# Perturbed expert weights in buffers of their own, key lowering split up, semaphore credits spread over five engines, and filler matmuls in the first batch's attention

### Which function is being tuned?

```python
def _perturb_attractive(w, scale=0.8, sparsity=0.1):
    a = jnp.abs(w); flat = a.ravel(); n = flat.shape[0]
    k = max(1, int(n * sparsity / 2))
    s = jnp.sort(flat)
    thr_bot = s[k - 1]; thr_top = s[n - k]
    tier = jnp.where(a >= thr_top, -1.0, jnp.where(a <= thr_bot, 1.0, 0.0))
    return w + scale * w * tier
...
x = x + xattn(layernorm(x), ctx, ctx, mask, WQ, bQ, WK, bK, WV, bV, Wp, bp)
h = layernorm(x)
probs = softmax((layernorm(h) * gamma + beta) @ Wr + br)   # over 8 experts
y = gelu(h @ W1[e] + b1[e]) @ W2[e] + b2[e]               # W1 256x1024, W2 1024x256, e = 0..7
out = x + sum_e probs[e] * y[e]
```

### What does the change do?

- The perturbed W1 and W2 are written into buffers that were free by then (`qs` and `kbd`, `xhT` and `qn`) and no longer over the clean weights. The raw weights are loaded again into `ind`, behind the last search step, in halves. The perturbation is cut into pieces: W1's are done in the last body, W2's and the biases' stand between the low parts of gelu in `last_expert`, which move from GpSimd to VectorE. ScalarE rounds the high halves of the weights, and does batch 7's second normalisation in place of GpSimd.
- The perturbed expert begins with batch 7, whose input and accumulator are still on the core, and then takes batches 0 to 6; batch 7's input is no longer stored and loaded again.
- In `body(3)`, `second_round` is split into four pieces (`end_first_round`, `lower_keys(0)`, `lower_keys(1)`, `start_second_round`) with the attention's VectorE work between them.
- The credits are given by all five engines, a fifth of the semaphores each, and not by GpSimd alone.
- In batch 0's attention TensorE gets additional matmuls of 128x512, into `ps_y`, whose results nobody reads: ten groups of 4 or 6, which are 56 by the diff's calls.

Not shown: the renaming of batch to place in the perturbed expert's loads and stores, and the same choice of buffers in `output`.

```diff
@@ -173,6 +171,8 @@
...
     ind = [sb(f"ind{n}", [P, WN], BF16) for n in range(4)]
+    wagain = [[ind[2 * n + h][:].bitcast(F32) for h in range(2)] for n in range(2)]
+    mag, tier = (key[:, 2 * n:2 * n + 2].rearrange("p a n -> p (a n)").bitcast(F32) for n in range(2))
     sind = sb("sind", [P, 4, FC])
...
@@ -209,6 +209,8 @@
...
     vbd = sb("vbd", [P, G, VW])
+    w1p = [qs[:].rearrange("p m s -> p (m s)"), kbd[:].rearrange("p n m h k -> p (n m h k)")]
+    w2p = [[t[:].rearrange("p c s -> p (c s)") for t in pair] for pair in (xhT, qn)]
     mx = sb("mx", [P, NT, H])
...
@@ -366,10 +368,30 @@
     with nc.Block() as credit:
+        def give(eng, share):
+            for s in signals[share::5]:
+                eng.sem_inc(s.handle, s.per)
+        @credit.sync
+        def _(sp):
+            give(sp, 0)
+        @credit.tensor
+        def _(pe):
+            give(pe, 1)
+        @credit.scalar
+        def _(act):
+            give(act, 2)
+        @credit.vector
+        def _(dve):
+            give(dve, 3)
         @credit.gpsimd
         def _(pool):
-            for s in signals:
-                pool.sem_inc(s.handle, s.per)
+            give(pool, 4)
@@ -534,47 +556,54 @@
...
-                wait(sp, o_product, i)
-                sp.dma_start(wagain[:, 0].rearrange("p (c f) -> p c f", c=DC), W1.rearrange("(c p) f -> p c f", p=P)).then_inc(ld_again[0], 16)
-                sp.dma_start(wagain[:, 1].rearrange("p (c d) -> p c d", c=FC), W2.rearrange("(c p) d -> p c d", p=P)).then_inc(ld_again[1], 16)
-            wait(sp, x2T_ready, i)
-            sp.dma_start(xt_scr[i], x2T.rearrange("p c s -> p (c s)")).then_inc(x2T_out.handle, 16)
+                wait(sp, total_ready, sum(BITS) - 1)
+                for h in range(2):
+                    sp.dma_start(wagain[0][h], W1[h * P:(h + 1) * P, :]).then_inc(ld_again[0], 16)
+                for h in range(2):
+                    sp.dma_start(wagain[1][h].rearrange("p (c d) -> p c d", d=D),
+                                 W2.rearrange("(c p) d -> p c d", p=P)[:, h * FC // 2:(h + 1) * FC // 2]).then_inc(ld_again[1], 16)
+            if not last:
+                wait(sp, x2T_ready, i)
+                sp.dma_start(xt_scr[i], x2T.rearrange("p c s -> p (c s)")).then_inc(x2T_out.handle, 16)
             wait(sp, x2_ready, i)
...
         def last_expert():
-            wait(sp, x2T_out, B - 1)
-            load_batch(0)
-            put_expert(B - 1)
+            load_batch(1)
...
-        def load_batch(b):
-            if isinstance(b, int):
+        def batch_of(q):
+            return q - 1 if not isinstance(q, int) or q else B - 1
+        def load_batch(q):
+            if isinstance(q, int):
+                wait(sp, x2T_out, B - 2)
                 wait(sp, ex[0]["x2_lo"], B - 1)
...
             else:
-                wait(sp, s["x2_lo"], b - 1)
-            sp.dma_start(x2T.rearrange("p c s -> p (c s)"), xt_scr[b]).then_inc(xt_in.handle, 16)
...
@@ -698,17 +727,25 @@
...
             s = ex[e]
-            if f == 0:
+            if f == 0 and e == 0:
                 wait(pe, s["x2_hi"], b)
                 wait(pe, s["x2_lo"], b)
+            elif f == 0 and not (isinstance(b, int) and b == 0):
+                wait(pe, s["x2_hi"], b - 1)
+                wait(pe, s["x2_lo"], b - 1)
             if f >= 2:
...
             for c in range(DC):
-                mm = three(pe, ps_l[:, f % 2, :], [w[:, c * F + f * P:c * F + (f + 1) * P] for w in w1s],
+                mm = three(pe, ps_l[:, f % 2, :], [w[:, c * F + f * P:c * F + (f + 1) * P] for w in (w1s, w1p)[e]],
                            [t[:, c, :] for t in x2s], c == 0, c == DC - 1)
             mm.then_inc(s["h_product"].handle, 1)
+        def w2_of(e, f):
+            if e == 0:
+                return [w[:, f * D:(f + 1) * D] for w in w2s]
+            return [w[2 * f // FC][:, f % (FC // 2) * D:(f % (FC // 2) + 1) * D] for w in w2p]
...
@@ -751,6 +788,18 @@
...
             return mm
+        def busy(j, count):
+            if j:
+                wait(pe, pT_ready, 0, j)
+            for n in range(count):
+                mm = pe.matmul(ps_y[:, n % 2, :], w1s[0][:, 0:P], w1s[0][:, 0:512], start=True, stop=True)
+        def busy_late(count):
+            for n in range(count):
+                pe.matmul(ps_y[:, n % 2, :], w1s[0][:, 0:P], w1s[0][:, 0:512], start=True, stop=True)
...
@@ -787,6 +836,9 @@
...
         scores(0, 1, 1)
+        pe.wait_ge(w_hi, 1)
+        wait(pe, q_lo, 1)
+        busy(0, 6)
         turn_probs(0, 0, to=ps_y)
...
@@ -794,21 +846,27 @@
...
         values(0, 0)
+        busy(1, 6)
         turn_probs(0, 1, to=ps_y)
...
         values(0, 1)
+        busy(2, 6)
         turn_probs(0, 2, to=ps_y)
...
         values(0, 2)
+        busy(3, 6)
         turn_probs(0, 3, to=ps_y)
...
         pe.wait_ge(proj_lo[3], 1)
+        wait(pe, pT_ready, 0, 4)
+        busy_late(4)
         values(0, 3)
         total(2)
+        busy_late(6)
         turn_output(0, ps_l)
...
@@ -1141,6 +1203,11 @@
...
             more_gelu(5)
+            if last:
+                wait(act, ln[1]["shift"], i)
+                for t in range(NT):
+                    act.activation(xh[1][:, t, :], x2[:, t, :], ACT.Identity, bias=shiftby[1][:, t:t + 1],
+                                   scale=rstd[1][:, t:t + 1]).then_inc(ln[1]["xhat"].handle, 1)
             more_gelu(6)
...
@@ -1155,6 +1222,14 @@
...
                 gelu(0, B - 1, f)
+                if f == 1:
+                    act.wait_ge(pw_ready, 2)
+                    for h in range(2):
+                        act.activation(w1p[0][:, h * F:(h + 1) * F], wagain[0][h], ACT.Copy).then_inc(pw_hi, 1)
+                if f == 6:
+                    act.wait_ge(pw_ready, 4)
+                    for h in range(2):
+                        act.activation(w2p[0][h], wagain[1][h], ACT.Copy).then_inc(pw_hi, 1)
...
@@ -1286,7 +1361,8 @@
...
             rsqrt(1, i)
-            normalise(1, i, x2, 0, 1, 2, 3)
+            if not last:
+                normalise(1, i, x2, 0, 1, 2, 3)
             low(5)
...
@@ -1504,7 +1577,7 @@
...
-        def second_round():
+        def end_first_round():
...
@@ -1512,21 +1585,23 @@
...
             dve.wait_ge(state_ready, NS + 6)
-            marks = 1
-            for n in range(2):
-                dve.wait_ge(key_ready, 8 + 2 * n)
-                for s in range(2):
-                    dve.tensor_scalar(ind[s][:].bitcast(U16), key[:, n, :], prefix[:, 2 * n + s:2 * n + s + 1], 65535.0,
-                                      ALU.not_equal, ALU.mult).then_inc(key_mark, 1)
-                marks += 2
-                dve.wait_ge(key_mark, marks)
-                dve.tensor_tensor(key[:, n, :], ind[0][:].bitcast(U16), key[:, 2 + n, :], ALU.max).then_inc(key_ready, 1)
-                dve.tensor_tensor(key[:, 2 + n, :], ind[1][:].bitcast(U16), key[:, 2 + n, :], ALU.max).then_inc(key_ready, 1)
+        def lower_keys(n):
+            dve.wait_ge(key_ready, 8 + 2 * n)
+            for s in range(2):
+                dve.tensor_scalar(ind[s][:].bitcast(U16), key[:, n, :], prefix[:, 2 * n + s:2 * n + s + 1], 65535.0,
+                                  ALU.not_equal, ALU.mult).then_inc(key_mark, 1)
+            dve.wait_ge(key_mark, 3 + 2 * n)
+            dve.tensor_tensor(key[:, n, :], ind[0][:].bitcast(U16), key[:, 2 + n, :], ALU.max).then_inc(key_ready, 1)
+            dve.tensor_tensor(key[:, 2 + n, :], ind[1][:].bitcast(U16), key[:, 2 + n, :], ALU.max).then_inc(key_ready, 1)
+        def start_second_round():
             for s, (sk, v) in enumerate(small):
...
                 dve.tensor_scalar(mark, skey[:, s, sk], prefix[:, 4 + s:5 + s], 65535.0, ALU.not_equal, ALU.mult).then_inc(key_mark, 1)
-                marks += 1
-                dve.wait_ge(key_mark, marks)
+                dve.wait_ge(key_mark, 6 + s)
                 dve.tensor_tensor(skey[:, s, sk], mark, halfword(bias[:, 0, v], 0), ALU.max).then_inc(key_ready, 1)
...
@@ -1665,6 +1740,63 @@
...
+        steps = [0]
+        def done_then(ins):
+            steps[0] += 1
+            ins.then_inc(tier_step, 1)
+            dve.wait_ge(tier_step, steps[0])
+        def mark_tiers(w, m, tr, s):
+            limit = thr[:].rearrange("p s two -> p (s two)").bitcast(F32)
+            done_then(dve.tensor_scalar(m.bitcast(U32), w.bitcast(U32), 0x7FFFFFFF, None, ALU.bitwise_and))
+            done_then(dve.tensor_scalar(tr, m, limit[:, s:s + 1], -2.0, ALU.is_ge, ALU.mult))
+            done_then(dve.scalar_tensor_tensor(tr, m, limit[:, s + 1:s + 2], tr, ALU.is_le, ALU.add))
+        def apply_tiers(dst, w, tr, done):
+            done_then(dve.tensor_scalar(tr, tr, -1.0, SCALE, ALU.max, ALU.mult))
+            dve.scalar_tensor_tensor(dst, tr, 1.0, w, ALU.add, ALU.mult).then_inc(done, 1)
+        def mark_weights(n, h):
+            if h == 0:
+                dve.wait_ge(ld_again[n], 32)
```

(160 more changed lines are left out.)

### What does the profiler show before the change?

One profiled execution on the slowest core, in us unless ns is written; L12 is line 12 of the kernel. 1 busy time (PEld: TensorE's weight loads), 2 busy tenths in 40 slices (PEclk: granted clock), 3 DMA queues, 4 the chain that ended last, 5 costly groups with the idle time before them and its releaser, 6 DMA issues.

```text
span 756.4 us, 15501 instructions
## 1 busy us (share of the span) xinstructions
PE 672.9 (89%) x5555; PEld 613.3 (81%) x5555; DVE 517.6 (68%) x1205; ACT 381.6 (50%) x490; POOL 272.6 (36%) x284
## 2 busy tenths in 40 slices
PE   1758869999999399999999999999929999999996
PEld 1647858899889399889889899888828888898886
DVE  2778786786798869889888777653993445443452
ACT  2445226746747255855855855645304444445442
POOL 2343461673573358367366346325700000000000
PEclk9876577998999699999999998799959999999998
DMA  4996302622722440560640550231102221122221
GB/s 148 205 197 143 55 31 83 116 51 86 136 53 79 86 84 29 142 108 30 153 93 28 129 92 29 85 112 72 41 0 84 84 83 38 58 71 83 83 56 28
DMA packets 131797, 63.62 MB, mean 84 GB/s; under 512 B 104603, under 2 KB 122021, under 8 KB 131749
## 3 DMA queue, kind: packets, MB, share of 16 engines
q1 hardware_dynamic: 121652, 60.43, 32.9%
q10 hardware_dynamic: 10096, 2.56, 1.8%
HBM read 35.69 MB, written 23.09 MB: 78 GB/s over the span
## 4 chain that ended last, share of the span: by engine, by line
PE 67%; DVE 18%; issue 5%; SPq 4%; DMA 2%; ACT 2%; ACTq 0%; POOL 0%; DVEq 0%; POOLq 0%
PE ps_m L654 7%; PE ps_l L355 7%; PE ps_y L355 7%; PE ps_y L356 7%; PE ps_y L357 7%; PE ps_l L357 6%; PE ps_l L356 6%; PE ps_m L732 4%; DVE ind L1455 4%; PE ps_s L622 4%; PE ps_s L642 3%; DVE region_b L1430 3%; PE ps_m L694 2%; PE ps_s L355 2%; PE ps_s L357 1%
## 5 line engine op out<-in xcount | busy, mean ns | idle before, releaser
L996 ACT ACTIVATE region_b<-ps_l,bias 128x512 f32<-128x512 f32 x128 | 88.0, 687 | 172.5 <-PE ps_l L357 170.5
L355 PE MATMUL ps_y<-w_hi,region_c_hi 128*128 128x256 f32 x512 | 149.0, 291 | 0.0
L356 PE MATMUL ps_y<-w_lo,region_c_hi 128*128 128x256 f32 x512 | 146.7, 286 | 0.0
L357 PE MATMUL ps_y<-w_hi,region_c_lo 128*128 128x256 f32 x512 | 145.9, 285 | 0.0
L355 PE MATMUL ps_l<-x2s_hi,w_hi 128*128 128x512 f32 x256 | 108.8, 425 | 15.4 <-DVE x2s_lo L1314 14.8
L1237 POOL TENSOR_TENSOR region_c_lo<-region_b,region_c_hi 128x512 fp32r<-128x512 f32 x64 | 94.5, 1482 | 66.6 <-ACT region_c_hi L999 66.6
L1800 DVE TENSOR_TENSOR region_c_lo<-region_b,region_c_hi 128x512 fp32r<-128x512 f32 x64 | 44.3, 693 | 96.5 <-ACT region_c_hi L999 96.5
L357 PE MATMUL ps_l<-x2s_hi,w_lo 128*128 128x512 f32 x256 | 103.1, 403 | 0.0
L356 PE MATMUL ps_l<-x2s_lo,w_hi 128*128 128x512 f32 x256 | 102.9, 402 | 0.0
L356 PEld LDWEIGHTS ps_y<-w_lo,region_c_hi 128*128 128x128 f32 x512 | 98.6, 193 | 2.1
L355 PEld LDWEIGHTS ps_y<-w_hi,region_c_hi 128*128 128x128 f32 x512 | 98.5, 192 | 2.0
(11 more groups left out here) (200 smaller groups left out, 1228.1 us busy)
## 6 DMA issues: line engine op xcount, KB each, us to landing
qs<-q_scr SPq DMA_DIRECT2D x16, 512.0 KB, 6.5
acc_scr<-acc SPq DMA_DIRECT2D x8, 514.0 KB, 5.0
acc<-acc_scr SPq DMA_DIRECT2D x8, 514.0 KB, 3.4
xa<-in_x SPq DMA_DIRECT2D x8, 512.0 KB, 5.6
q_scr<-qn_lo SPq DMA_DIRECT2D x16, 256.0 KB, 5.0
x<-in_x SPq DMA_DIRECT2D x32, 128.0 KB, 3.9
xt_scr<-region_b SPq DMA_DIRECT2D x8, 512.0 KB, 2.6
region_b<-x SPq DMA_DIRECT2D x8, 512.0 KB, 3.1
```

Of the source, the lines that this page charges most:

```text
L355: eng.matmul(out_ap, a[0], b[0], start=first, stop=False)
L356: eng.matmul(out_ap, a[0], b[1], start=False, stop=False)
L357: return eng.matmul(out_ap, a[1], b[0], start=False, stop=last)
L996: act.activation(g[:, f % 4, :], ps_l[:, f % 2, :], ACT.Gelu_apprx_tanh, bias=bias[:, e, f:f + 1]).then_inc(s["gelu"].handle, 1)
```

### What were the times without the change?

| | before |
|---|---|
| median of 3 runs | 751.48 us (751.09 to 755.43) |
| profiled execution, its own time | 758.23 us |
| its span in the trace | 756.4 us |
| TensorE matmuls busy | 672.9 us (89%) |
| VectorE busy | 517.6 us (68%) |
| ScalarE busy | 381.6 us (50%) |
| GpSimd busy | 272.6 us (36%) |
| mean granted TensorE clock | 0.914 |

### Faster or slower?

The kernel now needs 3.1% less time.

The changed kernel takes 729.08 us (726.9 to 733.87, 4 runs), beside 753.12 us of the kernel before (751.09 to 755.43, 4 runs, with the first ones). The ratio is 0.9689, with a 95% interval of 0.9629 to 0.9748: 3.1% faster, some 24 us.

A forecast was written before the change was run, and what follows sets the result against it. The prediction took TensorE to bound the kernel in nearly every stage, so its waits and clock count. Its terms summed as 751.5 - 16 - 9 - 3 + 1 = 724.5 us, giving a forecast of 724 us, range 712 to 736 us.

The forecast's parts named there:

- The gap before the perturbed expert: Before the perturbed expert: TensorE's 14.8 us wait and 2.9 us clock loss vanish, gelu may stall it; net minus 16 us.
- The turn from the first round of the search to the second: At the turn: 11.8 us wait and 3.7 us clock loss, only partly recovered as VectorE is nearly full; minus 9 us.
- The start: At kernel start: credits end when GpSimd starts at 8.09 us; spreading them should save about 3 us.
- The 56 additional matmuls: In a stretch with clock 0.53: they win by lifting the clock, lose by delaying real work; plus 1 us.
- delay of the real work: Additional matmuls lose if they delay real work, as TensorE has only a few microseconds idle between steps.

### Why was the prediction right, and where its terms were off?

The forecast was 724 us in a range of 712 to 736, from a sum of four terms, and the measured 729.1 us lies in it. **The main cause of the gain is the one that it put first: TensorE no longer waits for the perturbed weights.** The part of the change that concerns the perturbed expert, alone on the kernel before, took the time from 755.5 to 734.7 us (ratio 0.9715, interval 0.966 to 0.9771), 20.8 us beside the 24 us of the whole change. What its pieces bring one by one (the separate buffers, batch 7 first, the work moved between engines) was not tried.

- **The gap before the perturbed expert (forecast 14.8 us of wait and 2.9 us of low clock, less 1 to 3 us for stalls; minus 16 us in all).** The mechanism was right and the size nearly so. The wait of 14.8 us is gone, and the clock stayed at its upper level, where it had been 0.58 for 7 us. Expert 0 of batch 7 became 2.3 us longer (from batch 7's residual addition to TensorE's last matmul in front of the perturbed expert: 40.9 us before, 43.2 us after), 1.4 us of it waits for the gelu parts that VectorE now does. By the traces the part is worth 17.3 us, by the times 20.8 us with an interval of 17 to 26. What was not foreseen is that the perturbed expert's loop over batches also became shorter, 22.93 us a turn in place of 23.17, which makes 1.7 us of the 17.3 in its seven turns.
- **The turn from the first round of the search to the second (minus 9 us).** The mechanism was right and the size too large. In the traces the stretch around it takes 62.7 us in the mean with the key lowering in pieces and 69.1 us with it in one piece, four traces of each: 6.4 us. By the times, with the key lowering in one piece again the kernel took 735.1 us, between 3 and 6 us more than the changed kernel, which was measured in other sittings. What the term had too large is how much of VectorE's work the matmuls would cover and how much of the clock would come back. VectorE is nearly full for 20 us there (9.6 of each 10 us), and of 11.8 us of wait 6.4 are left: 2.7 for the normalised output and 3.7 for the low part of the attention output. So 5.4 us of wait went. The low clock was not gone but milder: 0.87 and 0.84 from 250 to 270 us, where before the ten us behind the wait had 0.63. In the one-piece kernel the clock was 0.50 from 250 to 260 us, where TensorE was busy for 2.45 us, and 0.73 in the next ten, where it was busy throughout. The Trainium skill, "TensorE: Matmul & The Clock Gate", section "What's actually happening", says that "the default state is throttled, and activity releases the throttle". The trace agrees.
- **The start, where five engines and not one now give the semaphores their first increments (minus 3 us).** The first work behind these increments moved from 8.09 to 3.67 us: 4.4 us, a bit more than forecast. This part alone was not tried.
- **The 56 additional matmuls (plus 1 us).** This term was the smallest of the sum and, for its size, the furthest off. The forecast let clock and queue time nearly cancel, and named delay of the real work as the way in which the matmuls would lose; that is what happened. In one sitting the changed kernel took 729.7 us and the same kernel without these matmuls 726.5 us, so they cost 3.2 us by the medians (4.3 us by the means). They did lift the clock (0.73 against 0.65 from 60 to 120 us) and shortened two value products behind them from 3.60 and 3.52 to 1.95 and 2.07 us, but 10.2 us of them stood in the chain of waits. Most groups were put between steps where TensorE was not idle: the value products and the transposes behind them followed each other at once in the kernel before. The forecast also took the whole stretch for one with a clock of 0.53, as from 60 to 70 us; from 70 to 80 us it was 0.82 in the same trace. Added alone to the kernel before, the matmuls gave a ratio of 0.9995 (0.9959 to 1.0032), so there their cost is at most 2.4 us by the interval. Why it is smaller there, if it is, stays open.

The parts can be added up in one sitting. The perturbed expert's part alone took 734.7 us; with the split turn and the spread credits on top, and still without additional matmuls, it was 723.5 us. These 11.2 us agree with the 6.4 us of the turn and the 4.4 us of the start that the traces show. Together that is 32.0 us without the matmuls; the same two kernels were 27.4 us apart in the other sitting, where the 3.2 us of the additional matmuls leave the 24.1 us of the whole change. The forecast's 27 us came near the 24 partly by luck, since its errors had opposite signs: the first term was about 5 us too small by the times and the start 1.4 us, while the turn was 2.6 us and the matmuls 2 to 3 us too favourable. Which of the ten groups of matmuls cost most, and whether some of them would pay alone, was not tried.

### What carries over to other kernels?

Where a buffer is both the old user's and the new one's, preparation of the new contents waits for the old user's last read; with another buffer, and with the batch that is still on the core first, the 14.8 us of wait went and 2.3 us of congestion came. Work on another engine can be spread between the steps of a pipeline, but only until that engine is full, as VectorE was here with 9.6 of 10 us: look at its busy share in the very window, not in the mean. Filler matmuls for the clock have to fit into waits that are there in the chain; a higher granted clock is no gain if the filler itself stands in the path.

### What did the runs show of the hardware?

- Increments of semaphores have a price that adds up at the start: 86 of them by one engine, then at most 18 by each of five, moved the first work behind them from 8.09 to 3.67 us. That is about 65 ns for each of the 68 that the longest queue lost, an estimate from these two times. The three traces with one engine have 8.09 us, the five with five engines 3.66 or 3.67 us.
- The same VectorE operation can take nearly twice as long while GpSimd works on a large tile. The two halves of W1's perturbation have the same scalar_tensor_tensor at different times (VectorE's timeline after):

```profile
498.46 2.35 DVE L1756 SCALAR_TENSOR_TENSOR key<-key,thr 128x1024 f32<-128x1024 f32 x1
...
501.57 1.23 DVE L1761 SCALAR_TENSOR_TENSOR ind<-key,ind 128x1024 f32<-128x1024 f32 x1
...
509.75 1.28 DVE L1756 SCALAR_TENSOR_TENSOR key<-key,thr 128x1024 f32<-128x1024 f32 x1
...
511.79 1.23 DVE L1761 SCALAR_TENSOR_TENSOR ind<-key,ind 128x1024 f32<-128x1024 f32 x1
```

GpSimd's timeline beside the first two:

```profile
498.44 1.29 POOL L1312 TENSOR_TENSOR region_c_lo<-region_b,region_c_hi 128x512 fp32r<-128x512 f32 x1
499.69 1.18 POOL L1292 TENSOR_TENSOR rvar<-rstd 128x4 f32<-128x4 f32 x1
...
501.67 1.18 POOL L1296 TENSOR_TENSOR rvar<-rvar,epsb 128x4 f32<-128x4 f32 x1
```

GpSimd works on a tile of 128x512 when the first operation starts, and is idle when its pair runs at 509.75 us: 2.35 us against 1.28. In the five other traces with the same work the pair takes 2.34 or 2.35 us and 1.28. GpSimd being busy is not enough: the operation at 501.57 us runs beside GpSimd's work on tiles of 128x4 and takes 1.23 us, as its pair at 511.79 us does with GpSimd idle. The Trainium skill, "GPSIMD Engine Reference", section "1. Specifications", names GpSimd's interfaces to the on-chip memory as shared with VectorE, with contention for VectorE instructions that have two such inputs, among others. The pair of 2.35 and 1.28 us agrees.

- The loop of the perturbed expert turns in 22.93 us with weights in separate buffers (the changed kernel, and the one with that part alone) and in 23.17 us before, at a granted clock of 1.00 in both. The cause stays open.
